# Routed experts: tiles of three per expert, or 79 packed tiles with their expert found by the routing

## What was changed

Each expert now gets as many tiles as its slots fill, at least one, and its first slot follows the last tile of the expert before it; 79 tiles hold any outcome of the routing (1024 x 6 slots and at most 127 lost per expert). The routing stage counts the slots of each expert on TensorE, sums them up on VectorE, and finds for every tile its expert (owner), that expert's place in a ring of weights, and the number of experts that have to be loaded. The ring holds 14 experts, all loaded in the routing stage; the other 18 are loaded as places come free, and SyncE waits for that on a register value. The expert stage goes tile by tile with two buffers: TensorE loads two registers per tile, waits on one, and addresses the weights with the other. Share and target row of a tile are picked by a one-hot product with its owner on VectorE. The choices come back in three pairs, and are added by halves of the tokens.

```diff
-CT = CAP // P
 SLOTS = E0 * CAP
+TILES0 = (T * K0 + E0 * (P - 1)) // P
+RING = 14
...
-AHEAD, BUFFERS, OUT_BUFFERS = 5, 6, 4
+AHEAD, BUFFERS, OUT_BUFFERS = 6, 6, 4
...
-        self.rows = st.sb("rows", [P, BUFFERS, CT, XW])
-        self.w_in = st.sb("expert_w_in", [P, 2, 2 * C * F0])
-        self.w_out = st.sb("expert_w_out", [FH, 2, 2 * D])
-        self.from_row, self.to_row = st.sb("from_row", [P, E0 * CT], I32), st.sb("to_row", [P, E0 * CT], I32)
+        self.rows = st.sb("rows", [P, BUFFERS, XW])
+        self.w_in = st.sb("expert_w_in", [P, RING, 2 * C * F0])
+        self.w_out = st.sb("expert_w_out", [FH, RING, 2 * D])
+        self.from_row, self.to_row = st.sb("from_row", [P, TILES0], I32), st.sb("to_row", [P, TILES0], I32)
+        self.owner, self.place = st.sb("tile_owner", [P, TILES0]), st.sb("ring_place", [P, TILES0], I32)
+        self.needed, self.tiles_before = st.sb("experts_needed", [P, TILES0], I32), st.sb("tiles_before", [P, E0], I32)
         self.rows_loaded = [k.count(f"expert_rows_loaded_{b}") for b in range(BUFFERS)]
-        self.in_loaded = [k.count(f"expert_in_loaded_{u}") for u in range(2)]
-        self.out_loaded = [k.count(f"expert_out_loaded_{u}") for u in range(2)]
-
-    def fetch_rows(self, pool, e):
-
-        for s in range(CT):
-            n = e * CT + s
-            pool.indirect_dma_start(out=self.rows[:, e % BUFFERS, s, :], out_offset=None, in_=slot_rows(self.k),
-                                    in_offset=bass.IndirectOffsetOnAxis(self.from_row[:, n:n + 1], 0))\
-                .then_inc(self.rows_loaded[e % BUFFERS].sem, 16)
-
-    def load_in(self, sp, e):
-        sp.dma_start(self.w_in[:, e % 2, :], self.k.dram["expert_w_in"][e * P:(e + 1) * P, :]).then_inc(self.in_loaded[e % 2].sem, 16)
-
-    def load_out(self, sp, e):
-        sp.dma_start(self.w_out[:, e % 2, :], self.k.dram["expert_w_out"][e * FH:(e + 1) * FH, :]).then_inc(self.out_loaded[e % 2].sem, 16)
+        self.ring_loaded = k.count("expert_ring_loaded")
+        self.weights_loaded = [k.count(f"expert_weights_loaded_{u}") for u in range(2)]
+
+    def fetch_rows(self, pool, m):
+
+        pool.indirect_dma_start(out=self.rows[:, m % BUFFERS, :], out_offset=None, in_=slot_rows(self.k),
+                                in_offset=bass.IndirectOffsetOnAxis(self.from_row[:, m:m + 1], 0))\
+            .then_inc(self.rows_loaded[m % BUFFERS].sem, 16)
+
+    def load(self, sp, e, done):
+        d, u = self.k.dram, e % RING
+        sp.dma_start(self.w_in[:, u, :], d["expert_w_in"][e * P:(e + 1) * P, :]).then_inc(done.sem, 16)
+        sp.dma_start(self.w_out[:, u, :], d["expert_w_out"][e * FH:(e + 1) * FH, :]).then_inc(done.sem, 16)
...
-    FETCHED = 2
+    FETCHED = 4
...
-            for e in range(2):
-                ex.load_in(sp, e)
-                ex.load_out(sp, e)
+            for e in range(RING):
+                ex.load(sp, e, ex.ring_loaded)
...
+            for j in range(NT):
+                last = nc.tensor.matmul(k.ps[:, LIST, COUNTS:COUNTS + E0], k.ones_bf[:], spent[:, j, :], start=j == 0, stop=j == NT - 1)
+            last.then_inc(counted.sem, 1)
...
+            dve.wait_ge(counted.sem, counted.at(1))
+            tiles_of = ends[0][:, PAD:]
+            s.link(nc.vector.tensor_scalar(tiles_of, k.ps[:, LIST, COUNTS:COUNTS + E0], float(CAP), 1.0 / P, ALU.min, ALU.mult))
+            s.link(nc.vector.tensor_scalar(tiles_of, tiles_of, 63.5 / P, 12582912.0, ALU.add, ALU.add))
+            s.link(nc.vector.tensor_scalar(tiles_of, tiles_of, 12582912.0, 1.0, ALU.subtract, ALU.max))
+            before = ends[0]
+            for n in range(5):
+                after, by = ends[1 + n % 2], 1 << n
+                s.link(nc.vector.tensor_tensor(after[:, PAD:], before[:, PAD:], before[:, PAD - by:PAD - by + E0], ALU.add))
+                before = after
+            end = before[:, PAD:]
+            s.link(nc.vector.tensor_tensor(first[:], end, tiles_of, ALU.subtract))
...
-            s.link(nc.vector.tensor_tensor(slot[:], bank, bc(k.iota[:, 1:2, :], wide), ALU.add))
+            s.link(nc.vector.scalar_tensor_tensor(slot[:], bc(first[:].unsqueeze(1), wide), float(P), bank, ALU.mult, ALU.add))
...
+            for tiles in (slice(0, -(-TILES // 2)), slice(-(-TILES // 2), TILES)):
+                shape = [P, tiles.stop - tiles.start, E0]
+                s.link(nc.vector.tensor_tensor(past[:, 0:shape[1], :], bc(tile_no[:, tiles].unsqueeze(2), shape), bc(end.unsqueeze(1), shape), ALU.is_ge))
+                s.link(nc.vector.reduce_sum(ex.owner[:, tiles], past[:, 0:shape[1], :], X_AXIS))
+            s.link(nc.vector.tensor_scalar(ex.owner[:], ex.owner[:], float(E0 - 1), None, ALU.min))
+            s.mark(nc.vector.tensor_scalar(in_ring[:], ex.owner[:], float(RING), -float(RING), ALU.is_ge, ALU.mult))
+            s.mark(nc.vector.tensor_scalar(ex.needed[:], ex.owner[:], 1.0, None, ALU.add))
+            s.link(nc.vector.tensor_copy(ex.tiles_before[:], end))
+            s.link(nc.vector.tensor_tensor(in_ring[:], in_ring[:], ex.owner[:], ALU.add))
+            s.link(nc.vector.tensor_scalar(past_ring[:], ex.owner[:], 2.0 * RING, -float(RING), ALU.is_ge, ALU.mult))
+            s.mark(nc.vector.tensor_tensor(ex.place[:], in_ring[:], past_ring[:], ALU.add))
...
+            sp.wait_ge(ex.ring_loaded.sem, ex.ring_loaded.at(32 * RING))
+            sp.sem_inc(weights.sem, RING)
+
+            def ready(e):
+                loaded = ex.weights_loaded[e % 2]
+                sp.wait_ge(loaded.sem, loaded.at(32 * ((e - RING) // 2 + 1)))
+                sp.sem_inc(weights.sem, 1)
+
+            for e in range(RING, E0):
+                tiles = sp.value_load(ex.tiles_before[0:1, e - RING:e - RING + 1], min_val=1, max_val=M)
+                sp.wait_ge(down.sem, tiles + down.base)
+                ex.load(sp, e, ex.weights_loaded[e % 2])
+                if e > RING:
+                    ready(e - 1)
+            ready(E0 - 1)
+            for r in range(0, K0, 2):
+                last_expert = E0 - K0 + r + 1
+                tiles = sp.value_load(ex.tiles_before[0:1, last_expert:last_expert + 1], min_val=1, max_val=M)
+                sp.wait_ge(landed.sem, tiles + landed.base)
                 row = (layer * K0 + r) * T
-                sp.dma_start(choices[:, r, first:stop, :], d["expert_out"][row + first * P:row + stop * P, :].rearrange("(i p) n -> p i n", p=P))\
-                    .then_inc(fetched[(r + half) % 3].sem, 16)
-
-            for e in range(2, E0):
-                sp.wait_ge(made.sem, made.at(e - 1))
-                ex.load_in(sp, e)
-                sp.wait_ge(down.sem, down.at(e - 1))
-                ex.load_out(sp, e)
-                if e >= E0 - 3:
-                    load_choice(e - E0 + 3)
-            for r in range(3, K0 - 1):
-                load_choice(r)
-            load_choice(K0 - 1, 0, 0, NT // 2)
-            load_choice(K0 - 1, 1, NT // 2, NT)
+                sp.dma_start(choices[:, r:r + 2, :, :].rearrange("p r i n -> p (r i) n"),
+                             d["expert_out"][row:row + 2 * T, :].rearrange("(i p) n -> p i n", p=P)).then_inc(fetched[r // 2].sem, 16)
...
-            for e in range(fetched_early, AHEAD):
-                ex.fetch_rows(nc.gpsimd, e)
-            for e in range(E0):
-                u = e % OUT_BUFFERS
-                pool.wait_ge(placed.sem, placed.at(e + 1))
-                for nth, s in enumerate(OUT_ORDER):
-                    n = e * CT + s
-                    pool.wait_ge(copied.sem, copied.at(e * CT + nth + 1))
-                    nc.gpsimd.indirect_dma_start(out=d["expert_out"], out_offset=bass.IndirectOffsetOnAxis(ex.to_row[:, n:n + 1], 0),
-                                                 in_=y[:, u, s, :], in_offset=None, bounds_check=SLOTS - 1, oob_is_err=False)\
-                        .then_inc(sent[u].sem, 16)
-                if e + AHEAD < E0:
-                    ex.fetch_rows(nc.gpsimd, e + AHEAD)
+            for m in range(fetched_early, AHEAD):
+                ex.fetch_rows(nc.gpsimd, m)
+            for m in range(M):
+                u = m % OUT_BUFFERS
+                pool.wait_ge(placed.sem, placed.at(m + 1))
+                pool.wait_ge(copied.sem, copied.at(m + 1))
+                nc.gpsimd.indirect_dma_start(out=d["expert_out"], out_offset=bass.IndirectOffsetOnAxis(ex.to_row[:, m:m + 1], 0),
+                                             in_=y[:, u, :], in_offset=None, bounds_check=SLOTS - 1, oob_is_err=False)\
+                    .then_inc(sent[u].sem, 16)
+                if m + AHEAD < M:
+                    ex.fetch_rows(nc.gpsimd, m + AHEAD)
...
+            def turn_rows(m):
+                b = m % BUFFERS
+                pe.wait_ge(rows_loaded[b].sem, rows_loaded[b].at(16 * (m // BUFFERS + 1)))
+                if m >= 2:
+                    pe.wait_ge(rows_t.sem, rows_t.at(m - 1))
                 for c in range(C):
-                    for s in range(CT):
```

(209 more changed lines are left out.)

54 lines of the change are left out of this document (14 added, 40 removed).

## The program it belongs to

```python
def _moe_block(x2d, wg_router, w_gate, w_up, w_down, ws_gate, ws_up, ws_down):
    scores = jax.nn.softmax(x2d @ wg_router.T, axis=-1)
    topk_w, topk_idx = jax.lax.top_k(scores, TOP_K)
    topk_w = topk_w / (jnp.sum(topk_w, axis=-1, keepdims=True) + 1e-20)
    flat_idx = topk_idx.reshape(-1)
    oh = jax.nn.one_hot(flat_idx, E, dtype=jnp.int32)
    pos = jnp.cumsum(oh, axis=0) - 1
    pos_in_e = jnp.take_along_axis(pos, flat_idx[:, None], axis=1)[:, 0]
    C = CAP_FACTOR * (T * TOP_K // E)
    valid = pos_in_e < C
    ...
    xe = jnp.zeros((E, C, D), x2d.dtype).at[flat_idx, safe_pos].add(x_rep)
    g = jnp.einsum('ecd,edf->ecf', xe, w_gate)
    u = jnp.einsum('ecd,edf->ecf', xe, w_up)
    ye = jnp.einsum('ecf,efd->ecd', jax.nn.silu(g) * u, w_down)
    y_tok = ye[flat_idx, safe_pos] * vmask
    y = jnp.sum(y_tok.reshape(T, TOP_K, D) * topk_w[..., None], axis=1)
    sh = jax.nn.silu(x2d @ ws_gate) * (x2d @ ws_up) @ ws_down
    return y + sh
```

## Where the time went without the edit

| what | before |
|---|---|
| median of 3 runs (lowest to highest) | 2723.74 us (2722.58 to 2728.88) |
| the profiled execution's own time | 2714.89 us |
| its span | 2713.2 us |
| TensorE busy | 2481.6 us (91%) |
| VectorE busy | 1516.8 us (56%) |
| ScalarE busy | 1045.8 us (39%) |
| GpSimd busy | 743.1 us (27%) |
| mean granted TensorE clock | 0.958 of full speed |

### One profiled run, no edit

The page is one execution under the profiler, slowest core; times in us unless marked ns, Lnnn a source line. Parts: engine busy times, 40 slices in busy tenths (PEclk is TensorE's granted clock), DMA queues, the critical chain, the costliest instruction groups (busy, mean ns, idle before and its releaser), DMA issues. The chain is left out here.

```text
span 2713.2 us, 36833 instructions
## 1 busy us (share of the span) xinstructions
PE 2481.6 (91%) x12374; PEld 1546.2 (57%) x12374; DVE 1516.8 (56%) x3985; ACT 1045.8 (39%) x2058; POOL 743.1 (27%) x1046
## 2 busy tenths in 40 slices
PE   6998999799999999899969988999999999988999
PEld 3235677544788885677632352355666666653355
DVE  5857333476666667333358648645535363547744
ACT  2563122122444443222215723721445363633721
POOL 3224677500000001577612332200112120231300
PEclk8999999999999999999978998999999999998999
DMA  4322665510000001355531022111000000023101
GB/s 142 99 70 66 180 208 162 190 40 27 17 13 13 13 13 51 97 162 164 168 116 40 19 78 71 35 28 44 28 9 18 9 18 8 1 63 77 42 24 45
DMA packets 98984, 180.79 MB, mean 67 GB/s; under 512 B 27824, under 2 KB 52928, under 8 KB 98170
## 3 DMA queue, kind: packets, MB, share of 16 engines
q1 hardware_dynamic: 74186, 116.37, 14.7%
q0 software_dynamic: 18432, 44.11, 5.6%
q10 hardware_dynamic: 6192, 18.09, 1.9%
HBM read 132.38 MB, written 52.43 MB: 68 GB/s over the span
## 5 line engine op out<-in xcount | busy, mean ns | idle before, releaser
L987 ACT ACTIVATE e<-ps 128x1024 f32<-128x1024 f32 (+3 forms) x384 | 294.2, 809 | 192.1 <-PE ps L889 191.1
L869 PE MATMUL ps<-ks,qs 96*128 96x512 bf16 (+3 forms) x768 | 244.7, 354 | 34.2 <-DMA ks<-k 14.7
L1005 DVE CUSTOM_DVE_ANT_0 ps<-ps,mask 128x128 f32<-128x128 f32 (+3 forms) x512 | 244.7, 506 | 46.5 <-PE ps L869 44.5
L1562 PE MATMUL ps<-expert_w_in,xt 128*128 128x352 f32 x768 | 243.1, 467 | 0.0
L1523 POOL DMA_INDIRECT scratch_expert_out<-y,to_row x192 | 195.0, 1015 | 99.2 <-issue 53.0
L889 PE MATMUL ps<-qs,ks 99*128 99x512 bf16 (+3 forms) x768 | 199.3, 330 | 10.5 <-ACT e L987 6.8
L1199 POOL DMA_INDIRECT rows<-scratch_expert_in,from_row x192 | 186.4, 971 | 77.7 <-issue 44.5
L848 POOL TENSOR_SCALAR_AFFINE_SELECT e<-e 128x256 f32<-128x256 f32 x256 | 104.7, 415 | 351.4 <-ACT e L987 349.2
L869 PEld LDWEIGHTS ps<-ks,qs 96*128 96x128 bf16 x768 | 71.0, 99 | 215.5 <-DVE raw L1007 69.9
L1007 DVE TENSOR_REDUCE raw<-ps 128x1 f32<-128x512 f32 x256 | 176.0, 687 | 27.4 <-PE ps L869 27.4
L908 PE MATMUL ps<-e,v 128*17 128x512 f32 (+3 forms) x1536 | 181.1, 499 | 4.5 <-POOL e L848 2.6
(11 more groups left out here) (292 smaller groups left out, 4681.2 us busy)
## 6 DMA issues: line engine op xcount, KB each, us to landing
expert_w_in<-in_expert_w_in SPq DMA_DIRECT2D x64, 352.0 KB, 4.4
scratch_expert_out<-zero ACTq DMA_DIRECT2D x24, 512.0 KB, 5.3
expert_w_out<-in_expert_w_out SPq DMA_DIRECT2D x64, 176.0 KB
choices<-scratch_expert_out SPq DMA_DIRECT2D x10, 1024.0 KB, 5.4
qs<-scratch_q_parts SPq DMA_DIRECT2D x145, 64.0 KB, 2.2
w<-in_diff_w SPq DMA_DIRECT2D x4, 1027.0 KB, 4.8
w<-in_shifted_w_qk SPq DMA_DIRECT2D x16, 256.0 KB, 2.6
w_in<-in_dense_w_in SPq DMA_DIRECT2D x16, 256.0 KB, 2.6
```

The lines of the kernel that those rows point to most:

```text
L869: nc.tensor.matmul(ps[:, at:at + w], qs[0:ROWS, h * T + i * P:h * T + (i + 1) * P], keys, start=True, stop=True).then_inc(ready.sem, 1)
L987: nc.scalar.activation(e[:, g % e_ring, :, 0:w], k.ps[:, bank:bank + 2, 0:w], ACT.Exp).then_inc(e_ready.sem, 1)
L1005: nc.vector.tensor_tensor_reduce(bank, bank, mask[:, BANK - w:BANK], 1.0, -3.0e38, ALU.add, ALU.max, best).then_inc(freed.sem, 1)
L1562: last = nc.tensor.matmul(k.ps[:, s, 0:2 * F0], xt[:, u, c, s * P:(s + 1) * P], w[:, :, c, :], start=c == 0, stop=c == C - 1)
```

## A guess before measuring

TensorE and GpSimd were both taken to bound the routed stage by the tile: 86 us off and 30 us back gave 2,668 us, and 30 us allowed for bare register loads made 2,698 us, range 2,645 to 2,800.

## Measured

The kernel now needs 3.4% more time.

The changed kernel took 2817.17 us (median of 4 runs, 2814.93 to 2820.6), the kernel before 2723.16 us (median of 4, 2722.07 to 2728.88). The ratio is 1.0345 with a 95% interval of 1.0327 to 1.0363: the change makes the kernel 94 us slower.

What follows compares the result with a forecast made beforehand.

Steps and rivals of the forecast that it cites:

- 17 tiles fewer are worth 43 us a layer: Routed stage: 79 instead of 96 tiles at 2.52 us each take off 43 us a layer, 86 us in two.
- The chain through SiLU and multiply: From gate products in each tile: perhaps 0.7 us for one tile, hidden under 1.2 us of project and next transposes.
- The loads leave 0.2 us of each tile bare: Two register loads on TensorE's queue behind the wait for hidden rows: 0.2 us a tile allowed, 30 us in all.
- The way to the other side: Loads and waits leave 0.7 us bare per tile, 110 us in all, ending at about 2,780 us; slower had 0.41.
- The loads of choices that come back in pairs: Layer's end: about eight half adds and a transfer of two choices after the last pair, some 10 us more a layer.
- The routing stage costs about 5 us a layer: Routing: compares and sums over about 1,270 elements, 1.4 us each, about 5 us a layer net of narrower tile lists.
- the prediction's sum: Whole kernel: 86 us off and 30 us back leave 2,668 us if TensorE keeps its pace.

## Afterwards

### Why the prediction was wrong

The forecast was 2,698 us, 25 us faster than the kernel before; it came out 94 us slower, above the range. The main cause is shown: two register loads in every tile on TensorE's own queue, behind the wait for the hidden rows, with the wait and the address work that hang on them, leave 1.13 us of TensorE bare in each of 158 tiles, 179 us. With these loads moved behind the gate products of the tile before, and nothing else changed, the kernel took 2683.68 us instead of 2817.17, 1.3% less than the kernel before (0.9873, 0.9848 to 0.9898); with the registers loaded once it took 2659.19 us.

- **17 tiles fewer are worth 43 us a layer, because both TensorE and GpSimd pay by the tile.** Right for a tile, too high for a layer. With the registers loaded once, and 79 tiles as in the change, a tile of the middle stretch is 2.49 us, against 2.54 in the profile before. But from the first transposes to the last projection the layer took 224.6 us instead of 255.6 in the first routed layer and 222.4 instead of 258.9 in the second: 31.0 and 36.5 us less. TensorE waited 11.4 and 10.3 us there for gathered rows, a wait that the prediction did not have.
- **The chain through SiLU and multiply fits under the projection and the next transposes.** Right: SiLU took 0.32 us and the multiply 0.34 us for one tile, and with the loads out of the way the gate products follow the hidden transposes after 0.21 us.
- **The loads leave 0.2 us of each tile bare.** This is the step that failed: it measured 1.13 us. The place was named rightly, and that the transposes and the chain's slack alone cover it, but 0.2 us was a guess that no row supported. The true size follows from the trace of the changed kernel: 1.5 us pass from the first load (403.6) to the first weight load (405.11). Two loads, one behind the other and about 0.65 us apart, are 1.3 us of these, the wait for the weights and the address work 0.2 us; and the transposes that run meanwhile are short. With a third load put into each tile, a tile took 0.68 us more at the full clock. The way to the other side was named, with 0.7 us and 2,780 us; its price was too low by more than a third. No row of the profile before prices a register load, so the upper end of the range, 2,800 us, had no more behind it than the 0.2 us.
- **The loads of choices that come back in pairs cost, with the later adds, about 10 us more a layer at the end.** Wrong: 0.5 us. From the last projection to the last statistics, the first routed layer took 545.3 - 529.3 = 16.0 us before and 591.2 - 574.7 = 16.5 us after. VectorE did add longer, but without a wait: the last pair of choices is asked for when the last tile that holds slots has landed, by about 535.6 us, and the kernel still runs some ten tiles after that (3.71 us each, until 573.6 us), since 79 is the most that any routing can need. The pair lands in 11.3 us (median), well inside these. The loads do cost once TensorE runs at its full pace, but earlier: with the registers loaded once, the longest of the waits for rows told of in the first point (3.5, 2.3 and 2.1 us) fall where these loads are under way.
- **The routing stage costs about 5 us a layer.** Nearly right: the list of rows was ready 3.7 us later in the first layer (265.6 against 261.9 us), 5.2 us more in the second, and the first transposes of the first layer started 1.0 us later.

Without bare loads the prediction's sum was 2,668 us, and the kernel with the registers loaded once took 2659.19 us. That this is so close is luck in part: the tiles gave 67.5 us and not 86, and the ends of the two layers cost 1 us and not 20.

The sum for the first layer, from the trace: 1.0 us at the start, 300.0 - 255.6 = 44.4 us from the first transposes to the last projection, 0.5 us at the end, 45.9 us. The first and the last of these are small; 79 x 1.13 - 17 x 2.54 = 46 us gives the middle one nearly. In the second layer the middle one is 307.6 - 258.9 = 48.7 us.

The Trainium skill, "Runtime: NRT & Kernel Launch", section "Instruction fetch mechanics", puts a register load, in what it tells of the preamble ahead of a kernel, at about 200 ns each. The trace has 0.30 us for the load itself, and about 0.65 us from one to the next with what is issued around it; taken as the whole price, the page's figure is too small for this kernel.

A rival was that the register-valued wait and the addressing are what costs. With the loads moved up both stay in every tile, and a tile fell from 3.71 us to 2.6 to 2.8 us; so they are not the main cause. They are not free either: in the changed kernel they stand bare behind the loads, some 0.2 us of the 1.5.

What stays open: with the loads moved up, a tile still takes 0.1 to 0.3 us more than in the kernel that loads once. In a tile whose gate products start at 403.93 the queue is through with the second load at 405.0, then come a wait and the address work, and the projection starts at 405.29, 1.36 us after the gate products; with the registers loaded once it starts after 1.19 us. So loads and address work together run past the gate products. What each of them is worth there was not tried by itself.

### What to carry to other kernels

A register load on a compute engine's queue is serial time of that queue: ask what work the array still has when the queue reaches the load, and put the load behind the longest stretch of issued work, one iteration ahead, never between a wait and the work it guards. Count the loads per iteration before counting the iterations saved: here 17 of 96 tiles were worth less than two loads in each of the other 79. When the trace names a releaser that was long done, ask the lines of the engine's own queue, since register work is not in the busy time. And when an edit takes something out, look in its trace for what else went with it: loading the registers once took the address work out too.

### What the runs showed of the hardware

- Loads of registers into TensorE's queue do not overlap one another: 0.30 us each by the record, about 0.65 us from one start to the next, and one more in each tile costs 0.68 us.
- Weights addressed by a register that does not change had no cost that could be seen in a tile (2.49 us). Address work that comes back in every tile is two records of about 0.05 us on the queue for each group of matmuls.
- Some loads take much longer. In the kernel before with two loads added, the second load of an expert took about 1.6 us in 12 experts of the first layer, and 0.30 us later on. The 12 zero stores of that layer go out between 298.9 and 411.4 us. Here is the last of them, and the two loads behind it, asked for by tile and by line:

```profile
L1669 ACTq DMA_DIRECT2D scratch_expert_out<-zero x1: 337/337/337, 411.4 to 411.4; - x1
...
L1557 PEldq TENSOR_LOAD <-from_row x1: 299/299/299, 412.0 to 412.0; - x1
...
L1557 PEldq TENSOR_LOAD <-from_row x1: 1610/1610/1610, 412.6 to 412.6; - x1
...
L1557 PEldq TENSOR_LOAD <-from_row x14: 296/300/310, 447.1 to 498.4; - x14
```

  The last line is the window 440 to 500 us. Each of the 12 slow loads starts about 1.3 us after the issue of one of the 12 stores, while the load 0.6 us after it took 0.30 us; in the second layer, which has no such stores, no load took over 0.31 us. With a third load in each tile of the changed kernel it is the third one that starts about 1.1 us after a store, and these 12 took 0.70 to 1.15 us. The changed kernel has the same stores and no load over 0.51 us, but there none starts between 0.6 and 3.4 us after one. So the slow loads go with the moment behind a store; why, and whether other traffic does the same, was not tried.
- While loads of choices are under way, gathers of rows take 6.6 us to land instead of 3.2 us (medians, with the registers loaded once).
- With three loads in a tile TensorE's granted clock fell to 0.58 after 2.20 us of idle time, and stayed at 1.00 in the steady stretch of the kernel with two, whose gaps are about 1 us.
